# Filling the stacks of query and key parts from SBUF instead of through a copy in DRAM

## The edit

The weights are laid out with the head ahead of the key dimension, so that the 16 rows of one head lie on 16 neighbouring partitions of its chunk. All four chunks are kept, in six rows of a buffer that the recurrence used before (`side`), the remainders and the gates move to other buffers, and so does the expert flow's `x_row`. The stores to DRAM are gone; each head of a group is loaded into its stack straight from the parts, with twelve transfers for a group where there were six. The waits follow the new buffers: a chunk of the second batch is written when the first batch's loads from it have landed. The strings of ORDER are replaced for all four engines (not shown).

```diff
-STACK_COUNT = 16 * 6
+STACK_COUNT = 16 * 6 * G1
...
-    parts = [query[:, 8 * f:8 * f + 8].transpose(2, 0, 1).reshape(D, -1) for f in range(2)]
-    parts += [key[8 * f:8 * f + 8].transpose(2, 1, 0).reshape(D, -1) for f in range(2)]
+    parts = [query[:, 8 * f:8 * f + 8].transpose(2, 1, 0).reshape(D, -1) for f in range(2)]
+    parts += [key[8 * f:8 * f + 8].transpose(2, 0, 1).reshape(D, -1) for f in range(2)]
...
-        s_sig, s_g = side[:, 0, :], side[:, 1, :]
-        parts = side[:, 0:3, :].rearrange("p a n -> p (a n)").bitcast(BF16).rearrange("p (c i n) -> p c i n", c=2, i=3)
-        rest = [side[:, 3 + i, :] for i in range(2)]
+        s_sig, s_g = side[:, 6, :], mlp_h[:, 2, :]
+        parts = side[:, 0:6, :].rearrange("p a n -> p (a n)").bitcast(BF16).rearrange("p (c i n) -> p c i n", c=4, i=3)
+        rest = [side[:, 6, :], mlp_h[:, 2, :]]
...
-        x_row = side[:, 5, :]
+        x_row = cent0[:]
...
-            def store_parts(b):
-                for c in range(4):
-                    need(sp, post[1], "dve", b, ("qk2", c), "p2")
-                    sp.dma_start(store[b, c // 2, c % 2].rearrange("i k h n -> (k h) i n"), parts[:, c % 2])\
-                        .then_inc(parts_stored[c % 2], 16)
...
-                if g == 0:
-                    for p in parts_stored:
-                        sp.wait_ge(p, b * (2 * PUT_COUNT) + 2 * PUT_COUNT)
                 half, h = divmod(G1 * g, H1 // 2)
+                if h == 0:
+                    need(sp, post[1], "dve", b, ("qk2", 2 + half), "p2")
                 for dst, which in ((qs, 0), (ks, 1)):
-                    for slot, part, n, times in (K_LOADS if which else Q_LOADS):
-                        src = store[b, which, half, part:part + n, :, h:h + G1, :]
-                        to = dst[K1 * slot:K1 * (slot + n * times), g % 2, :, :]
-                        if times > 1:
-                            src = src.broadcast_to([times, K1, G1, N])
-                        sp.dma_start(to, src if times > 1 else src.rearrange("i k h n -> (i k) h n"))\
-                            .then_inc(stack_loaded[g % 2], 16)
+                    for i in range(G1):
+                        at = K1 * (h + i)
+                        for slot, part, n, times in (K_LOADS if which else Q_LOADS):
+                            src = parts[at:at + K1, 2 * which + half, part:part + n, :]
+                            if times > 1:
+                                src = src.broadcast_to([K1, times, N])
+                            sp.dma_start(dst[K1 * slot:K1 * (slot + n * times), g % 2, i, :], src).then_inc(stack_loaded[g % 2], 16)
...
                     c = s[1]
                     need(act, f, "pe", b, s, "p")
-                    if c >= 2:
-                        act.wait_ge(parts_stored[c % 2], b * (2 * PUT_COUNT) + PUT_COUNT)
+                    if b and c < 2:
+                        for loads in stack_loaded:
+                            act.wait_ge(loads, ((b - 1) * (GROUPS // 2) + 2 * c + 2) * STACK_COUNT)
...
-                    if b:
-                        for p in parts_stored:
-                            dve.wait_ge(p, b * (2 * PUT_COUNT))
-                    else:
-                        need(dve, gru, "dve", B - 1, ("g5", JG - 1), "h")
+                    if b == 0:
+                        need(dve, gru, "pe", B - 1, ("out",), "o")
...
                     if kind == "rows":
                         dst = x_row
-                        need(dve, gru, "pe", B - 1, ("out",), "o")
+                        need(dve, post[0], "pe", B - 1, ("y",), "y")
```

More of the change, by code:

```diff
@@ L66 @@
 FIRST, MIXED = 8, 6
-STACK_COUNT = 16 * 6
+STACK_COUNT = 16 * 6 * G1
 Q_LOADS = [(0, 0, 1, 3), (3, 1, 1, 2), (5, 2, 1, 1)]
 K_LOADS = [(0, 0, 3, 1), (3, 0, 2, 1), (5, 0, 1, 1)]
-PUT_COUNT = 16
 E, FF, TOPK = 8, 512, 2
@@ L407 @@
 ORDER = {
[L408 to L420, removed]
@@ L421 @@
-    "pool": ("upup2up2up2uspusup2upusups2up2usp2upusup2u2supup2usp2u5xupxu10x2vxv3xvsxvxvx3vx2vx4vxvxvx2v2xvxv2xvx"
-            "v2x7v"),
+    "pe": ("s2pu2pswupupuqwpuqpurquqrsrqxurusquqpsprqrsuquprprurqurprqurpqurq2rsuqrursuqtqrtprqrpurtqtutrqtur2tq"
+            "rsturs2pqusqupsrpqsurqurpurprqruruqpuprqtqrutrqrurquqrsrsuqruqrqrtrq2rtqtrtsrtrtsts2pu2s2p2su2psusuq"
+            "sqpurpuqusqsuqurxrs2rqsrusqrsuqrurqgq2grqgrgrgrqgr2gr3gr4gs4gxsvx3gxgsvgsxsxs3gxvsx2gxsxs3gxv3gx4gvg"
+            "vxgs2gxgx2gsvgv3g2xsgx4gvgvgxgs3gv4gvxgsgv4gxsvgvgv7gv2gv2gxgvgv2gx4gx4gv3gv4gv4gv4gv4gv4gv4gv3gv4gv"
+            "3gvgvgx3gvgv4g6v"),
@@ new lines @@
+    "act": ("2s2pus3p2u3puqu2qupqwspupqru2ququ2pqp2qusprqupupsqurqsquq2pupqruquqpqutqtptrqsqptqutsu2tuspqrqsuq2pu"
+            "qu2pqp2qurq2u3psruquqpqpupqstqsrququqtuptrqu2quqsqtr2q2stq2tr4s2pu2s3p2supu2pu2qspsuqupuqp3squqrqsup"
+            "sq2su2sqru2quqsgq2gqgrq2gqs2gr8gs2g2s4gs2gsgv2s3gx4gs2gs2gv5gv3gsg2s3gxgsgv6gsv6gs3gvsgs3g2s2gv2gsx"
+            "9g2v7gx11gv8gv8gv7gv7gv5gv5gv2x4g2v"),
+    "dve": ("3spwpsp2su2pwupqpwrwuxqrpspxpsurq2srprpxusrprqrpsrsursrqprsptsustrqrtrtsp2rpqtstsurtwtpxrspspqur2spr"
+            "prurpqprsturptqrpsrsrsursq2strtrqrs2r2sr2trststp2s2pupsp2supq2spsusrspq2srxprsrsusr2sqsrsrq4rs4gr2gs"
+            "2gsg2v2gxg2s3g2x2g2xvgvxs2gsxsgxgxv2gsgsvgxgs2gsgx2gvgx3gsgxvgxgsgsvx4gvs3gvg2x2gv4gxvs2gs4g2sgvgxsg"
+            "2vgsxv8gsgx4g2vx2gv2gv6gxvgv5g2v7gv5gvgv4gv6gv2gxv3gv3gv2g3xgvgvxv"),
@@ L423 @@
+    "pool": ("upup2up2up2usp2usp2upusups2up2usp2up2usp2u2supup2usp2uxp3x2u9x2v3xv3xvx2vs2xvx5v2x4vxvxvx3vxv3xv2xv"
+            "2x6v"),
 }
@@ L499, in build @@
         xt_loaded = [sem(f"xt_{b}_loaded") for b in range(B)]
-        parts_stored = [sem("parts_even_stored"), sem("parts_odd_stored")]
         stack_loaded = [sem("stack_even_loaded"), sem("stack_odd_loaded")]
@@ L594, in build @@
         ys_store = nc.dram_tensor("ys_store", [TILES * P, D], F32, kind="Internal").ap()
-        store = nc.dram_tensor("parts_store", [B, 2, 2, 3, K1, H1 // 2, N], BF16, kind="Internal").ap()
         pb = ctx.enter_context(nc.psum_tensor("pb", [P, 4, 512], F32))
@@ L718, in _ @@
                          kT[:, 0, 0:WIN].unsqueeze(1).broadcast_to([P, TILES * D // WIN, WIN])).then_inc(rows_cleared, 16)
-            store_parts(0)
             load_stack(0, 0)
@@ L723, in _ @@
                 load_stack(0, g)
-            store_parts(1)
             for g in range(6, GROUPS):
@@ L732, in _ @@
             sp.wait_ge(out_stored, 16 * B)
-            for p in parts_stored:
-                sp.wait_ge(p, 2 * PUT_COUNT * B)
         def run(eng, name, does):
@@ L1223, in post_does @@
                         need(act, post[0], "pe", b + 1, ("y",), "y")
+                    if l and b:
+                        need(act, post[1], "dve", b - 1, ("qk2", 3), "p2")
                     need(act, f, "pe", b, s, "p")
@@ L1241, in post_does @@
                     need(act, f, "pe", b, s, "p")
-                    if c >= 2:
-                        act.wait_ge(parts_stored[c % 2], b * (2 * PUT_COUNT) + PUT_COUNT)
+                    if b and c < 2:
+                        for loads in stack_loaded:
+                            act.wait_ge(loads, ((b - 1) * (GROUPS // 2) + 2 * c + 2) * STACK_COUNT)
                     scale = K1 ** -0.5 if c < 2 else 1.0
-                    A(parts[:, c % 2, 0, :], bank_d, ACT.Copy, scale=scale).then_inc(FA, 1)
+                    A(parts[:, c, 0, :], bank_d, ACT.Copy, scale=scale).then_inc(FA, 1)
                 elif kind == "qk2":
@@ L1248, in post_does @@
                     need(act, f, "dve", b, ("qk", c), "r")
-                    A(parts[:, c % 2, 1, :], rest[c % 2], ACT.Copy).then_inc(FA, 1)
+                    A(parts[:, c, 1, :], rest[c % 2], ACT.Copy).then_inc(FA, 1)
             def glob_does(b, s):
@@ L1568, in post_does @@
                     scale = K1 ** -0.5 if c < 2 else 1.0
-                    V.scalar_tensor_tensor(rest[c % 2], bank_d, scale, parts[:, c % 2, 0, :], ALU.mult, ALU.subtract).then_inc(FV, 1)
+                    V.scalar_tensor_tensor(rest[c % 2], bank_d, scale, parts[:, c, 0, :], ALU.mult, ALU.subtract).then_inc(FV, 1)
                 elif kind == "qk2":
@@ L1572, in post_does @@
                     need(dve, f, "act", b, s, "p1")
-                    V.tensor_tensor(parts[:, c % 2, 2, :], rest[c % 2], parts[:, c % 2, 1, :], ALU.subtract).then_inc(FV, 1)
+                    V.tensor_tensor(parts[:, c, 2, :], rest[c % 2], parts[:, c, 1, :], ALU.subtract).then_inc(FV, 1)
             def glob_does(b, s):
```

## The computation

```python
xn = _layernorm(x, axis=-1)
q = jnp.einsum('bnd,hkd->bnhk', xn, query_proj)
k = jnp.einsum('bnd,hkd->bnhk', xn, key_proj)
v = jnp.einsum('bnd,hvd->bnhv', xn, value_proj)
sim = jnp.einsum('bnkh,bmhk->bnhm', q, k)
attn = jax.nn.softmax(sim * scale, axis=1)
o = jnp.einsum('bnhm,bmhv->bnhv', attn, v)
```

## The kernel as it stood

| what | value |
|---|---|
| times of three runs | 440.69, 454.64, 455.4 us |
| profiled execution, and its span | 441.13 us, 439.3 us |
| spans of the cores | 433.4 to 439.3 us |
| TensorE busy | 383.9 us (87%) |
| VectorE, ScalarE, GpSimd busy | 330.4, 307.0, 160.6 us |
| TensorE busy, 240 to 260 us | 17.0 of 20 us, granted clock 0.83 |
| TensorE busy, 260 to 290 us | 28.5 of 30 us |
| TensorE busy, 320 to 360 us | 37.5 of 40 us |
| TensorE busy, 390 to 412 us | 19.6 of 22 us |
| store of an output from SBUF, 256 KB, issue to landing | 2.1 us |

### Its profile

One profiled execution on the slowest core, in us unless ns is written; L12 is line 12 of the kernel. 1 busy time (PEld: TensorE's weight loads), 2 busy tenths in 40 slices (PEclk: granted clock), 3 DMA queues, 4 the chain that ended last, 5 costly groups with the idle time before them and its releaser, 6 DMA issues. The chain is left out here.

```text
span 439.3 us, 7654 instructions; the slowest of 8 cores (433.4 to 439.3 us)
## 1 busy us (share of the span) xinstructions
PE 383.9 (87%) x2751; PEld 201.7 (46%) x2751; DVE 330.4 (75%) x661; ACT 307.0 (70%) x697; POOL 160.6 (37%) x155
## 2 busy tenths in 40 slices
PE   1779979978999898878877898999998998998996
PEld 0346546545456465423444564456454342722232
DVE  3788999988699998786975536978968723786964
ACT  2337686689468668648656556798897798698863
POOL 1346455533276623025358804124211110246110
PEclk9969999999999999999999699999999999999999
DMA  7980000000000000000003496562444220133201
GB/s 186 325 228 2 1 1 2 2 1 2 0 1 2 0 1 2 1 0 0 2 1 101 99 263 177 135 171 70 132 154 134 60 62 0 60 88 90 70 1 48
DMA packets 17045, 29.43 MB, mean 67 GB/s; under 512 B 6352, under 2 KB 9552, under 8 KB 16880
## 3 DMA queue, kind: packets, MB, share of 16 engines
q1 hardware_dynamic: 13824, 18.07, 14.9%
q0 software_dynamic: 3184, 10.88, 8.4%
HBM read 22.78 MB, written 6.16 MB: 66 GB/s over the span
## 5 line engine op out<-in xcount | busy, mean ns | idle before, releaser
L1806 POOL TENSOR_TENSOR vsc<-vrow,rinv 128x256 f32<-128x256 f32 x30 | 18.4, 614 | 110.1 <-DVE rinv L1595 102.6
L1582 DVE TENSOR_REDUCE nmax<-pb 128x1 f32<-128x512 f32 x64 | 42.0, 680 | 7.9 <-PE pb L747 7.8
L1195 ACT ACTIVATE scratch<-pb,stat 128x128 f32<-128x128 f32 x128 | 36.5, 375 | 13.2 <-DVE stat L1503 13.2
L747 PE MATMUL pq<-wqkv,vrow 128*128 128x512 f32 x64 | 35.8, 665 | 5.4 <-DVE vrow L1460 2.8
L1582 DVE TENSOR_REDUCE nmax<-pq 128x1 f32<-128x512 f32 x32 | 21.7, 680 | 14.7 <-PE pq L747 14.7
L1762 POOL TENSOR_TENSOR scratch<-scratch 128x1024 f32<-128x1024 f32 x11 | 25.9, 2356 | 15.1 <-DVE scratch L1474 15.0
L1772 POOL COPY vb<-va 128x512 f32<-128x512 f32 x12 | 7.3, 610 | 65.8 <-ACT va L1177 65.8
L747 PE MATMUL o_bank<-ex,vsc 128*64 128x512 f32 x128 | 30.8, 604 | 0.1
L747 PE MATMUL pb<-vb,scratch 128*64 128x65 f32 x256 | 22.0, 227 | 4.8 <-issue 2.1
L747 PEld LDWEIGHTS pb<-vb,scratch 128*64 128x64 f32 x256 | 17.4, 137 | 17.7 <-issue 9.8
L1162 ACT ACTIVATE o1T<-pq 128x512 f32<-128x512 f32 x32 | 18.3, 596 | 9.9 <-PE pq L747 9.7
(11 more groups left out here) (349 smaller groups left out, 1058.8 us busy)
## 6 DMA issues: line engine op xcount, KB each, us to landing
parts_store<-side SPq DMA_DIRECT2D x8, 384.0 KB
network<-in_network SPq DMA_DIRECT2D x2, 789.0 KB, 13.8
wqkv<-in_wqkv SPq DMA_DIRECT2D x2, 768.0 KB, 11.9
qs<-parts_store SPq DMA_DIRECT2D x16, 96.0 KB
ks<-parts_store SPq DMA_DIRECT2D x16, 96.0 KB
w_global<-in_global SPq DMA_DIRECT2D x1, 1280.0 KB, 19.0
qs<-parts_store SPq DMA_DIRECT2D x16, 64.0 KB
ks<-parts_store SPq DMA_DIRECT2D x16, 64.0 KB
```

The lines of the kernel that those rows point to most:

```text
L747: return pe.matmul(o, l, r, start=start, stop=stop, skip_group_check=True)
L1195: last = A(prob[u % 2][:, r, :], sims[:, P * r:P * r + P], ACT.Exp, bias=top[:, r:r + 1])
L1582: V.tensor_reduce(nmax[:, c % 8:c % 8 + 1], s_bank[c % 4], X, ALU.max, negate=True).then_inc(GV, 1)
L1806: G.tensor_tensor(vsc[:, w % 2].rearrange("p (m a) d -> p m a d", a=2), vrow[:, m:m + 2, 2 * V1 * p:2 * V1 * (p + 1)].rearrange("p m (a d) ...
```

## Forecast, written ahead of the run

TensorE was taken to set the pace where the change acts, transfers mattering only for late stacks. A gain of 1 to 3 us and a partly hidden loss of 2 to 5 nearly cancel: 440 us against 440.7, range 430 to 450.

## Measured

New time over old: 1.025, so slower.

The kernel takes 452.77 us (452.56 to 452.98), against 440.69 and 441.89 us before: a ratio of 1.025, with a 95% interval of 1.022 to 1.028. It is slower by 2.5%, and outside the predicted range. (Slow runs, in which the cores of one die have a lower granted clock, such as the 454.64 and 455.4 us of before, are left out of every ratio here.)

A forecast was written before the change was run, and what follows sets the result against it.

The forecast's parts named there:

- the loss by issuing: Chain at the end, 390 to 410 us: twelve transfers a group instead of six cost 2 us surely, up to 5.
- The gain of 1 to 3 us: 240 to 260 us: stack transfers from SBUF start 4 to 6 us sooner; the new order uses TensorE's 3.0 us idle.
- The slack: First stack: there at about 259.6 us, first product at 268.2, so the removed DRAM trip has about 8 us to spare.
- The faster landing: Loads out of SBUF may land in near the 2.1 us of the output store, against 3.63 us before.
- The wait for stacks: TensorE's waits for stacks are 8.4 us in all, so loads have little room and only part of the loss hides.
- The way to 452 us that was named: ScalarE waits for batch 0's last loads before overwriting chunk 1; batch 1's loads come late: about 452 us; slower by over 2%: 0.23.
- the order moves the rest by a few us: New order of the engines' work: moves what is left after gain and loss by a few us either way.

## Looking back

### Why the prediction was wrong

The forecast was 440 us, between 430 and 450, with gain and loss nearly equal; measured are 452.8, slower by 2.5%. The main cause: for each group of two heads the change fills the two stacks, one of queries and one of keys, with twelve transfers where there were six, all from SyncE's one queue, which then needs 7.6 us to issue a group where it needed 3.3. Near the end, where a group is wanted every 6.8 us on the mean (382.57 to 409.93 us for four groups before), this queue issues without a gap from 388.89 to 428.71 us and sets the pace. With four transfers of the same bytes and rows, and the change's order and waits kept, the kernel took 443.4 us instead of 452.8 and was level with the one before (ratio 1.003, interval 0.999 to 1.007).

- **The step that failed: the loss by issuing, counted as a delay of 2 to 5 us.** The prediction put twelve issues at 5.7 to 6.5 us, added a landing of 2.1, and counted the growth of one load, 2 us once or up to 5 us over the three groups waited for near the end. Without the collision told below the loss is 1.8%, some 8 us. The issues measured 7.6 us. The 2.86 us from which they were doubled are those of five issues, up to the start of the sixth; all six took 3.3. And the prediction never held the time for one group against the interval at which groups are wanted: at 7.6 us against 6.8 a serial queue falls back a little more with each group. From the start of the fourth group of batch 1 (the second of a core's two sequences) to the end of the seventh's issuing, 7.5 us were lost. Of these 4.3 are the seventh group's own longer issuing, and less the 2.0 that its faster landing gives back this is close to the 2 us that were counted; 3.2 are the falling back, of which a single issue of 2.02 us makes 1.4. With twelve transfers in the old order the fourth group started 1.6 us earlier than before, and the kernel still took 447.97 us (ratio 1.013, interval 1.005 to 1.020). With eight of the twelve issues made tiny (16 rows of 64 bytes that nobody waits for), the kernel still took 445.9 and 447.7 us: the issues cost by themselves.
- **What it did not see: a collision.** The longer issuing holds the last stack of batch 0 back until 340 us, into two loads of expert weights that GpSimd issues at 338.58 and 339.86. TensorE stood 2.59 us for that stack and had a granted clock of 0.50, its lower level, from 344 to 350. With those two loads cut to a sixteenth the kernel took 449.65 us: this part is 3.1 us, and 1.8% remains (1.2% to 2.4%) without it.
- **The gain of 1 to 3 us did not come where the time is set.** The slack was read rightly: the first stack left 8.8 us earlier, and the first product started at 267.9 us instead of 268.2. The idle time of TensorE from 240 to 260 us, which the new order was to use, grew from 3.0 to 6.0 us on the slowest core, as on the others of its die. On the four cores of the other die it fell to 0.1 to 0.2 us, so there TensorE could use the stretch, but the time is that of the slowest core. There ScalarE stands from 245.97 to 252.53 us and TensorE 5.9 us behind it; what they stand for stays open.
- **The faster landing was read rightly,** 2.1 us as an estimate, 1.8 as measured from the start of the last issue (1.2 from its end, against 3.2 out of DRAM). It gives back 2.0 us and is outweighed by 4.3 us more of issuing.
- **The wait for stacks was read too high.** The 8.4 us that the prediction took as TensorE's waits count weight loads and matmuls each for itself; the matmuls stood 3.2 us, and 8.4 us after the change.
- **The way to 452 us that was named is not the one taken;** that the time fits is luck. It was ScalarE's wait for the last loads of batch 0 before it writes batch 1's chunks. ScalarE did wait there, 2.6 us; with chunks in a buffer of their own and that wait gone the kernel took 451.9 us (ratio 1.023). What stood at that place was TensorE, for the stack itself.
- **That the order moves the rest by a few us** did not hold for the time by itself: with the DRAM copy and six transfers the new order took 443.3 us, a ratio of 1.000 (0.995 to 1.006). With the twelve, and batch 1's odd chunks in a buffer of their own, it seems to matter: the kernel took 447.97 us in the old order (interval of the ratio 1.005 to 1.020) and 451.94 in the new (1.015 to 1.030), but the intervals overlap.

The Trainium skill, in "DMA: Bandwidth & Descriptors", section "Rules for kernel authors", asks for many small transfers to be coalesced into one, and says of issuing from several engines that it saves only the sequencer's issue time. The trace agrees with the first: the same bytes in a third of the transfers were issued in 2.5 us instead of 7.6. No run here issues the stacks from a second engine; but it was issue time, not the DMA engines (busy for 0.36 of the time from 390 to 420 us), that ran out.

What stays open: whether moving 16 rows at a time adds something beyond its issues. Twelve real transfers without the burst took 449.65 us, four with eight tiny ones about 447. A group's issuing differs between the two by about 0.8 us, which over the four groups from the fourth to the seventh would make about 3 us, enough to explain it; no run holds the issues equal and changes only the rows.

### What to carry to other kernels

Count what a change does to the issuing queue as a rate: transfers for a group times the time of one issue, against the shortest interval at which groups are wanted, not against the mean over the span or the latency of one load. A trip through DRAM that is off the path and lets the loads be few and large can be cheaper than direct copies that must be many (440.7 us against 452.8 here). If the direct copies are wanted, lay the data out so that few transfers fill a stack: with two for each the time was level, though no kernel here does that with the right rows. And a longer issue also shifts each landing by some us: look for what bursts beside the new time.

### What was not expected of the hardware

An issue on SyncE's queue cost 0.43 us at the median (0.52 on the mean) for 16 rows of 64 bytes, 0.59 us at the median for 16 to 48 rows of 1 KB and 0.58 us for 96 rows: it depends little on what it moves. A stand of 2.59 us was followed by 6 us at half the clock, so that a late stack can cost more than the wait that the profile names. It need not: on core 5 of the same execution the clock stayed at 1.00 from 344 to 350 us, after a stand of 2.1 us.
